# A routed-expert stage cut into halves of eight and eight token tiles in place of six and ten, with GpSimd waiting at each tile's end

### What is the reference?

```python
def _L0_ffn_ref(hidden_states, gate_w, gate_bias, Wg, Wu, Wd, Sg, Su, Sd):   # E = 64, TOP_K = 8
    x = hidden_states.reshape(B * S, H)
    rw = _route(x, gate_w, gate_bias)          # 8 of 64 experts for each token, with weights
    expert_out = jax.vmap(lambda gw_, uw_, dw_: _mlp(x, gw_, uw_, dw_))(Wg, Wu, Wd)
    routed = jnp.einsum('eth,te->th', expert_out, rw)
    shared = _mlp(x, Sg, Su, Sd)
    return (routed + shared).reshape(B, S, H)
...
x = _layernorm(x + _L0_ffn_ref(x, ...), axis=-1)
x = _layernorm(x + _L1_attn_ref(x, ...), axis=-1)
```

### What does the change do?

The halves become 8 and 8 tiles, which makes 8 and 8 bodies; the sum stays 16. The second half's scatter and all gathers wait at the end of every tile until the tile's 8 transfers have landed; within a tile at most 4 are in flight, as before. The first half's scatter keeps its waits. The loop that sums gathered rows beside the bodies still has 6 turns (`MINGLED`), now in bodies 10 to 15; tiles 6 and 7 are gathered with the first half, into the slots of the first half, and summed where they were summed before. ScalarE waits for the sums of the first 8 tiles before the attention's first exponentials.

```diff
-    TILES = (NT * 3 // 8, NT - NT * 3 // 8)
+    TILES = (NT // 2, NT // 2)
...
+    MINGLED = NT - BODIES[0] - 2
...
             n = t - FIRST[1]
+            if n < 0:
+                return gb[:, t % 4]
             return late_slot if n % 4 == 3 else gb2[:, n % 4]
...
                         n = TOP_K * (t - FIRST[f]) + k
-                        if n >= FLYING:
+                        if n >= FLYING and (f == 0 or k >= FLYING):
                             pool.wait_ge(s_sc[f][n % FLYING], 16 * (n // FLYING))
                         pool.indirect_dma_start(out=xd[f], ...).then_inc(s_sc[f][n % FLYING], 16)
+                    if f == 1:
+                        for r in range(FLYING):
+                            pool.wait_ge(s_sc[f][r], 16 * (TOP_K // FLYING) * (t - FIRST[f] + 1))
...
             def bring(f, t, slot):
                 for k in range(TOP_K):
-                    n = TOP_K * t + k
-                    if n >= FLYING:
-                        pool.wait_ge(g_in[n % FLYING], 16 * (n // FLYING))
-                    if k == FLYING - 1 and t != FIRST[f]:
-                        pool.sem_inc(rows_back, 1)
+                    if k >= FLYING:
+                        pool.wait_ge(g_in[k % FLYING], 16 * (TOP_K // FLYING * t + k // FLYING))
                     pool.indirect_dma_start(out=slot[:, k], ...).then_inc(g_in[k % FLYING], 16)
-            def last_landed(f):
                 for r in range(FLYING):
-                    pool.wait_ge(g_in[r], 16 * ((FIRST[f] + TILES[f]) * TOP_K // FLYING))
+                    pool.wait_ge(g_in[r], 16 * (TOP_K // FLYING) * (t + 1))
                 pool.sem_inc(rows_back, 1)
...
-                if n == 3:
+                if n == 2:
                     rstd_of(2 * B + 1)
-                if n == 7:
+                if n == 5:
                     rstd_of(2 * B + 2)
...
             act.wait_ge(s_vvs, 2)
+            act.wait_ge(comb, TOP_K * TILES[0])
             stage_values(0, 0)
...
-            with v.Fori(0, TILES[0]) as t:
+            with v.Fori(0, MINGLED) as t:
                 s0 = v.snap(t * 8 + (8 * BODIES[0] + 16))
                 v.wait_ge(rows_back, t + 1)
                 dve_body(t + (BODIES[0] + 2), s0, t)
-            for t in range(BODIES[0] + 2 + TILES[0], NT):
-                dve_body(t, 8 * t)
```

More of the change, by code:

```diff
@@ L433, in bring @@
                 for k in range(TOP_K):
-                    n = TOP_K * t + k
-                    if n >= FLYING:
-                        pool.wait_ge(g_in[n % FLYING], 16 * (n // FLYING))
-                    if k == FLYING - 1 and t != FIRST[f]:
-                        pool.sem_inc(rows_back, 1)
+                    if k >= FLYING:
+                        pool.wait_ge(g_in[k % FLYING], 16 * (TOP_K // FLYING * t + k // FLYING))
                     pool.indirect_dma_start(out=slot[:, k], out_offset=None, in_=od[f],
-                                            in_offset=bass.IndirectOffsetOnAxis(ap=idx[:, t, k:k + 1], axis=0)).then_inc(g_in[n % FLYING], 16)
-            def last_landed(f):
+                                            in_offset=bass.IndirectOffsetOnAxis(ap=idx[:, t, k:k + 1], axis=0)).then_inc(g_in[k % FLYING], 16)
                 for r in range(FLYING):
-                    pool.wait_ge(g_in[r], 16 * ((FIRST[f] + TILES[f]) * TOP_K // FLYING))
+                    pool.wait_ge(g_in[r], 16 * (TOP_K // FLYING) * (t + 1))
                 pool.sem_inc(rows_back, 1)
@@ L453, in _ @@
                 bring(0, t, gb[:, t % 4])
-            last_landed(0)
             rstd_of(2 * B)
@@ L467, in _ @@
                 bring(1, t, back_slot(t))
-            last_landed(1)
             def qk_parts(b):
```

### Where does the old version spend its time?

One profiled execution on the slowest core, in us unless ns is written; L12 is line 12 of the kernel. 1 busy time (PEld: TensorE's weight loads), 2 busy tenths in 40 slices (PEclk: granted clock), 3 DMA queues, 4 the chain that ended last, 5 costly groups with the idle time before them and its releaser, 6 DMA issues.

```text
span 786.0 us, 12574 instructions
## 1 busy us (share of the span) xinstructions
PE 586.5 (75%) x3464; PEld 345.3 (44%) x3465; DVE 517.3 (66%) x1203; ACT 383.4 (49%) x858; POOL 315.0 (40%) x337
## 2 busy tenths in 40 slices
PE   1843930499992999999156698987978999868885
PEld 0342620489892989898002122322322232424443
DVE  7487981256561667776287589796776785296775
ACT  1401410166661666666103466663845777557773
POOL 7222577777774477300657432724220000020001
PEclk9985975599996999999655779896979999979999
DMA  6998721377763687664643610225025000000000
GB/s 206 405 323 261 272 76 47 117 215 208 213 197 100 180 225 207 190 168 125 164 108 94 163 28 9 55 54 143 1 70 106 3 1 1 1 1 0 14 14 28
DMA packets 102606, 94.19 MB, mean 120 GB/s; under 512 B 11756, under 2 KB 87628, under 8 KB 102348
## 3 DMA queue, kind: packets, MB, share of 16 engines
q1 hardware_dynamic: 94378, 76.96, 33.6%
q0 software_dynamic: 8192, 16.79, 7.6%
HBM read 46.02 MB, written 47.24 MB: 119 GB/s over the span
## 4 chain that ended last, share of the span: by engine, by line
PE 39%; DVE 18%; POOL 14%; issue 10%; DMA 9%; ACT 4%; SPq 4%; POOLq 0%; DVEq 0%; ACTq 0%
POOL xd L424 13%; PE ps L1316 6%; PE ps L1306 6%; PE ps L1209 6%; DVE mx L953 6%; DMA xd<-xt,idx 5%; PE ps L1448 5%; PE ps L1223 4%; PE ps L1296 4%; SPq L254 2%; PE ps L1204 2%; PE ps L1217 2%; DMA arena<-mT 2%; DVE xt L683 2%; DVE tmp L683 2%
## 5 line engine op out<-in xcount | busy, mean ns | idle before, releaser
L953 DVE TENSOR_REDUCE mx<-ps 128x2 f32<-128x1024 f32 x128 | 153.1, 1218 | 66.4 <-PE ps L1296 66.0
L590 ACT ACTIVATE big<-ps 128x512 f32<-128x512 f32 x256 | 140.6, 596 | 85.3 <-PE ps L1306 84.4
L424 POOL DMA_INDIRECT xd<-xt,idx x128 | 130.0, 1016 | 63.3 <-issue 55.4
L377 POOL TENSOR_SCALAR rstd<-mv 128x4 f32<-128x4 f32 x20 | 4.9, 245 | 309.0 <-DVE mv L675 309.0
L1296 PE MATMUL ps<-arena 72*128 72x512 bf16 (+1 forms) x256 | 90.1, 434 | 31.2 <-SPq L259 17.7
L1306 PE MATMUL ps<-arena 75*128 75x512 bf16 (+1 forms) x256 | 95.5, 415 | 21.6 <-DMA arena<-mT 10.0
L536 ACT ACTIVATE sg<-ps 128x176 f32<-128x176 f32 x128 | 40.6, 318 | 124.5 <-PE ps L1209 124.5
L1209 PE MATMUL ps<-arena,xbT 128*128 x512 | 100.7, 320 | 0.1
L875 DVE COPY xbT<-ps 128x256 f32<-128x256 f32 x128 | 53.9, 421 | 63.0 <-PE ps L1204 61.3
L1204 PE MATMUL ps<-idf,big 128*128 128x128 f32 x256 | 51.3, 282 | 58.7 <-DMA big<-xd 52.7
L1223 PE MATMUL ps<-arena,hmT 96*128 x512 | 80.0, 279 | 0.1
(11 more groups left out here) (201 smaller groups left out, 852.7 us busy)
## 6 DMA issues: line engine op xcount, KB each, us to landing
big<-xd SPq DMA_DIRECT2D x64, 256.0 KB
od<-big SPq DMA_DIRECT2D x64, 256.0 KB, 2.6
xd<-zeros SPq DMA_DIRECT2D x1, 9216.0 KB, 67.2
arena<-scr SPq DMA_DIRECT2D x96, 96.0 KB
xd<-zeros SPq DMA_DIRECT2D x1, 7168.0 KB, 22.0
arena<-w_gu SPq DMA_DIRECT2D x1, 5632.0 KB
scr<-places SPq DMA_DIRECT2D x32, 128.0 KB
arena<-w_d SPq DMA_DIRECT2D x1, 2816.0 KB
```

Source lines behind the costliest of these rows:

```text
L424: pool.indirect_dma_start(out=xd[f], out_offset=bass.IndirectOffsetOnAxis(ap=idx[:, t, k:k + 1], axis=0), in_=xt[:, t], in_offset=None).th ...
L590: act.activation(ering[:, HG * (mt % 2) + h], ps[:, 4 + h % 2, :], ACT.Exp, scale=SCALE).then_inc(exp_ready, 1)
L953: v.tensor_reduce(mx[:, k, TB * h + 2 * a:TB * h + 2 * a + 2], ps[:, 2 * a:2 * a + 2, :], AX_X, ALU.max).then_inc(s1_free, 1)
```

### What were the times without the change?

| what | us |
|---|---|
| time, median of 3 runs (lowest to highest) | 783.08 (780.03 to 784.39) |
| the profiled execution's own time | 787.82 |
| its span in the trace | 786.0 |
| PE busy in the span | 586.5 (75%) |
| DVE busy | 517.3 (66%) |
| ACT busy | 383.4 (49%) |
| POOL busy | 315.0 (40%) |
| routing of the first half on DVE, from its first to its last instruction | 52.09 to 72.11 |
| scatters, first to last start | 73.05 to 246.28 |
| gathers of the first half, first start to last end | 262.29 to 323.26 |
| norm after the experts, POOL's part for the first four tiles | 370.42 to 371.77 |
| gathers of the second half, first start to last end | 376.02 to 517.27 |

### Did it help?

Run time went up by 3.2%.

The changed kernel takes 806.98 us (median of 10 runs, 803.51 to 816.01) against 783.47 us before (median of 10). The ratio is 1.0315, with a 95% interval of 1.0278 to 1.0351: slower by about 24 us; the run at 816.01 us was in the slow state and is not in the ratio. The profiled execution took 806.36 us, with a span of 804.6; its PE is busy 587.3 us (586.5 before), so no work was added on PE. The profiled execution of before was 4 us above its median, so the two traces differ by 18.6 us where the medians differ by 23.5.

What follows compares the result with a forecast made beforehand. The prediction took POOL's scatter before the first body, then PE through the bodies, to bound the kernel. Its terms, 20.2 + 2 - 13.9 - 2 + 2 = 8.3 us, gave about 791 us, range 783 to 799.

Steps and rivals of the forecast that it cites:

- the 16 more scatters: Ahead of the first body on POOL: 16 scatters at 1.26 us each make it 20.2 us later.
- the longer routing: Before the first scatter: the first routing, 20 us before the change, handles 8 tiles in place of 6, 2 us more.
- PE's pause between the halves: PE stands still from about 237.8 to 251.7 us while the second scatter ends; this should go, giving back 13.9 us.
- the restart: PE's stretch at a clock of 0.63 after the pause between the halves; about 2 us given back.
- the second scatter's wait at a tile's end: Second half's scatter: waits cost some 1.3 us a tile; it ends near 257 us, before the eighth body, near 272.
- the first half's gathers take some 90 us from about 280 and should keep ahead of the bodies that sum them: Gathers beside the bodies: 64 at about the scatter's pace with a wait a tile; no time added in the sum.
- the 2 us that the forecast put on longer waits for the last three tiles of the second half: Second half's gathers: fewer, but the last three tiles each wait longer and tile 15 already ends a wait; 2 us added.
- The way out that the forecast named: Attention's first transfers, without tiles 6 and 7 gathered beside them, come back some 10 us sooner: then about 781 us.

### Why the prediction had the direction right and the size wrong

The change made the kernel slower by 24 us (783.5 to 807.0 us); 791 was forecast, with a range of 783 to 799. The main cause is one that the forecast had put at nothing beside the bodies: GpSimd's new wait, at the end of each tile, for its gathers to land. With those waits taken out of all gathers, and the halves and the scatter's waits kept, the kernel takes 790.6 us, 16.8 us less by the ratios. Of the two parts, taking the first half's waits out alone gave 12.4 us, taking the second half's out alone 3.8. By the intervals of the ratios each of these differences is known to about 5 us either way. The halves of eight with no such wait anywhere took 789.1 us, 0.5% over the kernel before.

- **Right: the scatter, the pause and the bodies.** The forecast put 22.2 us on the 16 more scatters and the longer routing ahead of the first body, and gave back 13.9 us for PE's pause between the halves and 2 for the restart. PE started the bodies 23.7 us later (147.90 to 171.64), the pause went (PE busy 23.03 of 24 us where the halves meet), and the statistics behind the last body ended 8.2 us later (370.33 to 378.52), where the forecast's terms up to there give 6.3. Three sizes within it were off. The first scatter started 6.1 us later, not 2: the routing took 24.6 us in place of 20.0 and started 1.5 us later. The 16 more scatters took 17.7 us, not 20.2 (from the first to the last start of the first half's 87.4 us in place of 69.7); that 22.2 came near 23.7 is in part luck, as these two errors offset each other. And the second scatter's wait at a tile's end cost 1.8 to 2.6 us a tile over the pace of 1.26, not 1.3, so it ended near 267 us and not 257; the eight bodies still hid it.
- **Wrong: the step "the first half's gathers take some 90 us from about 280 and should keep ahead of the bodies that sum them".** They started at 283.1 and took 104.5 us, 13 us a tile where the step had 11.3. It had priced the wait from the scatter's median time to landing, 2.3 us. At the end of a gathered tile it took 3.5 to 4.3 us until the next tile's first gather, against 1.25 us inside a tile, and the last gather took 5.8 us to land. The size decides: had they taken the 90 us, from the same start they would have ended near 373, by this estimate 5 us before the instruction behind them was ready to run. The gathers did keep ahead of the sums; but the step asked only after the reader of the rows, not after what stands behind the gathers on GpSimd. There stands the small instruction that computes the norm for the attention's first tiles. Its input was ready at 378.5 us and it ran at 387.9, because the gathers of tiles 6 and 7, slowed by the waits and not needed until 425, had moved ahead of it. That is 9.3 us. PE, after standing still for 10 us, came back at a granted clock of 0.50 (the first four matmuls took 3.78 us in place of 1.98). Up to the next norm 1.4 us more were lost, but the halves with no wait at any tile's end lost 1.2 there with no late norm, so these are not shown to come from the clock. With the norm moved ahead of the last of these gathers alone, the kernel took 803.0 us, 7.9 us less by the ratios: this order is part of the cause, and the moved gather then held up the next norm by 3.9 us.
- **Mis-sized: the 2 us that the forecast put on longer waits for the last three tiles of the second half.** The stretch from the third norm to the fourth took 58.15 us in place of 52.17, and between 58 and 59 us in every kernel that kept the waits in the second half's gathers, 52.2 to 52.6 in every kernel without. DVE waited 7.6 us there for the rows of tile 15, where it had waited 0.3.
- **The way out that the forecast named is not shown to have come.** It was that the attention's first transfers might come back sooner with tiles 6 and 7 no longer gathered beside them. From the second to the third norm the changed kernel did take 67.4 us in place of 73.4: a small transfer that had taken 7.17 us to land took 4.39, and PE's clock in the stretch behind it was 1.00 in place of 0.84. But with the waits taken out of the second half's gathers alone, and tiles 6 and 7 moved all the same, the stretch took 71.0 us and the transfer 7.02: 3.6 of the 6.0 us went with those waits, in one execution of each, which fits that taking them out gave only 3.8 us. In the kernel with the halves alone the same stretch was 3.5 us shorter than before, which is part of why that kernel lost only 4 us although its first norm came 9.9 us later. What shortened the transfer is left open.

By the traces the account is 8.2 (the bodies' end) + 9.3 (the first norm behind the gathers) + 1.4 (up to the second norm) - 6.0 (to the third) + 6.0 (to the fourth) - 0.3 (the rest) = 18.6 us; the other 5 us of the 23.5 between the medians are not in these two executions, of which the one of before was 4 us above its median.

The Trainium skill, in "DMA: Bandwidth & Descriptors", section "Anatomy of one DMA — SWDGE (gpsimd) path", gives a transfer from GpSimd a fixed cost of about 2 us and puts most of it on the wait for the write's receipt. The trace agrees for the scatter, whose median time to landing is 2.2 us for 64 KB. For a tile's end beside the bodies' loads and stores the better price is the measured gap from the last start to the next, 3.5 to 4.3 us for the gathers and 3.0 to 3.9 us for the scatter itself.

### What carries over to other kernels?

A wait for landing at the end of every batch does not cost the latency once but once for each batch, less the pace of issue: here some 3 us on every 10 us of gathers. Its price is read where such waits stand beside the same traffic, not from the median of a stream that runs free (here 3.5 to 4.3 us from start to start, where 2.3 us to landing and 0.3 of issue were assumed). Before such a wait is called hidden, go down the waiting engine's own program and ask what stands behind it and when that is wanted; compare the batch's end with that moment and not only with the reader of the batch. Where work moves ahead on an engine that takes its program in order, as GpSimd did here with two tiles' gathers, see whether it has passed an instruction that is wanted sooner.

### What did the runs show of the hardware?

Beside the bodies, gathers of 64 KB with at most four in flight started every 1.25 us and seldom waited for a landing, so their latency does not show in a free-running stream (81.6 us from the first start to the last of 64, with the waits taken out of the first half's gathers). In the changed kernel each of the seven drains between tiles beside the bodies left 3.5 to 4.3 us from one start to the next, and the last gather took 5.8 us to land: more than the scatter's median time to landing, 2.2 us in the same trace, would suggest. The granted clock fell from 1.00 to 0.50 in the 10 us in which PE stood still, the lower of its two levels (1.2 of 2.4 GHz).
